# Quantised cross-attention: the exponential's bias on GpSimd, and more of the turned-weight copies on VectorE

## The edit

The bias moves from VectorE to GpSimd, as an unrolled list of 128 instructions with fixed addresses; VectorE's own wait for the maximum goes with it. Of each 16 units VectorE now copies five (1, 4, 7, 10, 13) from PSUM instead of two (2 and 9), and ScalarE eleven instead of fourteen.

```diff
-        ON_VECTOR = (2, 9)
+        ON_VECTOR = (1, 4, 7, 10, 13)
...
                 nc.gpsimd.memset(q_int[:, :, :, PARTS * D:], 0.0).then_inc(pads_ready, 1)
+
+                def shift(hp, u):
+
+                    p, j = u // B, u % B
+                    pool.wait_ge(top_ready, UNITS * hp + (u + 1))
+                    at = hp * 2 + p + j * HEADS
+                    nc.gpsimd.tensor_scalar(bias[u % 2][:], top[u % 2][:], q_neg[:, at:at + 1], LN255,
+                                            ALU.mult, ALU.add).then_inc(bias_ready, 1)
+
+                for hp in range(PAIRS):
+                    for u in range(UNITS):
+                        shift(hp, u)
...
                 def maxima(hp, u):
-                    p, j = u // B, u % B
                     dve.wait_ge(s_made, UNITS * hp + (u + 1))
                     vec.tensor_reduce(top[u % 2][:], psum[:, 2 * (u % 2) * BANK:(2 * (u % 2) + 2) * BANK], AX.X,
                                       ALU.max).then_inc(top_ready, 1)
-                    dve.wait_ge(top_ready, UNITS * hp + (u + 1))
-
-                    vec.tensor_scalar(bias[u % 2][:], top[u % 2][:], q_neg[:, bass.ds(hp * 2 + (p + j * HEADS), 1)],
-                                      LN255, ALU.mult, ALU.add).then_inc(bias_ready, 1)
```

## What the kernel has to compute

```python
q = jnp.transpose(q * scale, (0, 2, 1, 3))        # scale = 1/4
q = _fq_sym(q, axis=-1); k = _fq_sym(k, axis=-1); v = _fq_sym(v, axis=2)   # 8-bit levels
attn = jnp.einsum('bhqd,bhkd->bhqk', q, k)
attn = jax.nn.softmax(attn.astype(jnp.float32), axis=-1)
attn = _fq_unsigned(attn, axis=-1)                # row maximum / 255 is the step
out = jnp.einsum('bhqk,bhkd->bhqd', attn, v)
```

## The kernel as it stood

| | before |
|---|---|
| time, median of 3 | 1825.44 us (1822.63 to 1827.1) |
| the profiled execution's own time | 1816.57 us |
| span of the profiled execution | 1814.8 us |
| first and last start of the exponentials of the 128 units | 1404.8 and 1712.1 us |
| ScalarE busy, 1450 to 1690 us, by 50 us | 45.3, 45.9, 44.8, 45.4 us (and 36.5 of the last 40) |
| VectorE busy in the same stretches | 43.7, 40.8, 43.4, 42.9 us (and 35.4 of 40) |
| TensorE busy in the same stretches | 37.7, 34.2, 34.6, 38.2 us (and 27.7 of 40) |
| granted TensorE clock in the same stretches | 0.83, 0.85, 0.88, 0.80 (0.87) |

### Profiler output for the unedited kernel

How to read it: one execution, slowest core, us unless ns; L and a number is a source line. 1 busy time by engine, 2 the same in 40 slices (tenths; PEclk the granted TensorE clock), 3 DMA queues, 4 the chain that set the end, 5 groups by cost and what they waited for, 6 DMA issues and landing times. The chain is left out here.

```text
span 1814.8 us, 28912 instructions
## 1 busy us (share of the span) xinstructions
PE 1471.7 (81%) x10823; PEld 991.7 (55%) x10823; DVE 1108.9 (61%) x1942; ACT 852.0 (47%) x1727; POOL 459.3 (25%) x592
## 2 busy tenths in 40 slices
PE   5639999999976578889998879999995776677535
PEld 3426777778874233344445657777774444444323
DVE  4787888886425557545523233333437888888866
ACT  3435556565433245531001024343433889989734
POOL 1599989998802610000000000000001000000000
PEclk9868999998868689989999989999997788878867
DMA  2211333113110440043222410100000000000000
GB/s 91 70 34 43 83 82 83 33 46 90 36 36 15 58 72 3 2 134 101 82 87 72 144 62 24 35 23 26 32 15 18 1 2 1 0 0 0 1 1 24
DMA packets 88873, 79.80 MB, mean 44 GB/s; under 512 B 57311, under 2 KB 71775, under 8 KB 88559
## 3 DMA queue, kind: packets, MB, share of 16 engines
q1 hardware_dynamic: 88271, 78.07, 16.5%
q10 hardware_dynamic: 504, 0.41, 0.2%
HBM read 64.43 MB, written 7.47 MB: 40 GB/s over the span
## 5 line engine op out<-in xcount | busy, mean ns | idle before, releaser
L426 POOL TENSOR_TENSOR a_x_blocks<-a_x_blocks,a_xt_blocks 64x31 f32<-64x31 f32 (+15 forms) x248 | 197.2, 795 | 19.4
L421 POOL TENSOR_TENSOR a_xt_blocks<-a_l_blocks,a_x_blocks 64x31 f32<-64x31 f32 (+15 forms) x248 | 176.7, 713 | 63.1 <-DMA a_l_blocks<-delta_blocks 43.3
L2182 PE MATMUL psum<-c_xw,c_w_qkv 128*128 128x512 f32 x384 | 165.3, 593 | 0.0
L2818 ACT ACTIVATE e_e<-psum,e_bias,e_q_scale 128x1024 f32<-128x1024 f32 x128 | 156.4, 1222 | 14.7 <-DVE e_bias L2927 14.4
L2923 DVE TENSOR_REDUCE e_top<-psum 128x1 f32<-128x1024 f32 x128 | 156.2, 1220 | 8.9 <-PE psum L2704 8.4
L2672 POOL MEMSET e_k_own<- 64x1024 bf16 x4 | 3.8, 945 | 551.3 <-POOLq L62 551.1
L2716 PEld LDWEIGHTS psum<-ident_bf,e_e_big 128*128 128x128 bf16 x1024 | 71.3, 111 | 125.9 <-DVE e_e_big L2932 121.0
L2716 PE MATMUL psum<-ident_bf,e_e_big 128*128 128x128 bf16 x1024 | 95.6, 248 | 52.5 <-DVE e_e_big L2932 50.0
L2704 PE MATMUL psum<-e_k_own,e_q_t 128*128 128x512 bf16 x256 | 93.7, 455 | 35.8 <-ACT e_e L2818 32.8
L2182 PEld LDWEIGHTS psum<-c_xw,c_w_qkv 128*128 128x128 f32 x384 | 72.8, 190 | 91.2 <-issue 90.9
L2825 ACT COPY e_e_t<-psum 128x1024 bf16<-128x1024 bf16 x112 | 114.3, 1020 | 17.1 <-PE psum L2716 16.3
(11 more groups left out here) (432 smaller groups left out, 3132.6 us busy)
## 6 DMA issues: line engine op xcount, KB each, us to landing
a_alpha<-delta_alpha SPq DMA_DIRECT2D x16, 512.0 KB, 5.2
c_mix<-expert_weights SPq DMA_DIRECT2D x16, 512.0 KB, 4.0
c_aw<-expert_weights SPq DMA_DIRECT2D x16, 512.0 KB, 3.9
c_w_qkv<-in_expert_qkv SPq DMA_DIRECT2D x16, 384.0 KB, 4.5
d_w_qkv<-in_heads_qkvo SPq DMA_DIRECT2D x16, 384.0 KB, 3.2
b_stack<-b_parts SPq DMA_DIRECT2D x90, 64.0 KB
a_w_qk<-in_delta_heads SPq DMA_DIRECT2D x8, 256.0 KB, 4.0
a_w_v<-in_delta_heads SPq DMA_DIRECT2D x8, 256.0 KB, 5.8
```

Of the source, the lines that this page charges most:

```text
L421: gp.tensor_tensor(outer[here, 0:below, 0:j + 1], l_blocks[here, j, j + 1:].unsqueeze(2).broadcast_to([LANES, below, j + 1]), x_blocks[her ...
L426: gp.tensor_tensor(x_blocks[here, j + 1:, 0:j + 1], x_blocks[here, j + 1:, 0:j + 1], outer[here, 0:below, 0:j + 1], ALU.subtract).then_inc ...
L2182: mm = nc.tensor.matmul(bank[2 * kind + half][:], w_slot[p][:, kind, ct, :], xw[p][:, ct, cols(half)], start=False, stop=True, skip_group_ ...
L2818: nc.scalar.activation(e[u % 2][:], psum[:, 2 * (u % 2) * BANK:(2 * (u % 2) + 2) * BANK], ACT.Exp, bias=bias[u % 2][:], scale=q_scale[:, b ...
```

## Forecast, written ahead of the run

After the change the two-unit loop of exponential, scores, maximum and bias was to bound the attention at 1.95 us a unit; pairs fall from 38.8 to 36.4 us, eight times 2.4 makes 19 us less: 1806 us, range 1792 to 1827.

## On the chip

New time over old: 0.9912, so faster.

| | before | after |
|---|---|---|
| time, median | 1824.3 us (5 runs, 1822.25 to 1827.1) | 1804.04 us (5 runs, 1803.04 to 1814.06) |
| ratio, 95% interval | | 0.9912 (0.9888 to 0.9935) |
| the profiled execution's own time | 1816.57 us | 1814.06 us |
| first and last start of the 128 exponentials | 1404.8, 1712.14 us | 1414.68, 1709.18 us |
| between them | 307.3 us | 294.5 us |

The change makes the kernel 20 us faster. The 128 exponentials began 9.9 us later after the change, behind stages that the diff doesn't touch; in the eight traces of this study that start lies anywhere from 1400.2 to 1414.7 us.

What follows compares the result with a forecast made beforehand.

Steps and rivals of the forecast that it cites:

- The forecast of 19 us less: Whole kernel: eight pairs of heads in the quantised attention each save 2.4 us, 19 us in all.
- ScalarE alone sets the steady pace: Steady attention stretch: ScalarE, never idle, sets 2.10 us a unit; after the change neither engine's work stops 2.0 us.
- ScalarE's three copies fewer: Attention: ScalarE loses three of fourteen copies a pair, 0.90 us each, 2.7 us a pair.
- its 1.95 us: Two-unit loop of exponential, scores, maximum, bias: 3.9 us with GpSimd's bias, 1.95 us a unit.
- VectorE loses 5.8 us a pair: Attention: VectorE sheds the bias and the wait ahead of it, 0.21 + 0.15 us in each of 16 units.
- Nothing is gained where TensorE runs at a low clock: Attention stretches at low clock: TensorE alone fills over 2 us of a unit, so the change gains nothing there.
- The strongest way to the other side: VectorE's 0.68 us rounding delays GpSimd's bias 0.5 us each; loop 4.5 us, kernel about 1833 us; chance of slower 0.15.
- 36.4 us a pair: Attention: expected time of a pair after the change, keys' copies and low-clock stretches included, instead of 38.8 us.

## Looking back

### Why the prediction came out, and where a step of it did not

**The main cause of the measured outcome.** The kernel went from 1824.3 to 1804.0 us mainly because VectorE was relieved of the bias and of the wait ahead of it. With the bias moved to GpSimd alone it took 1808.9 us, 0.9928 of the kernel before on the same chip (0.9904 to 0.9953). With GpSimd still making the bias, but VectorE given back the same wait and an instruction of the same cost that nothing reads, it took 1820.4 us on another chip, 0.9985 of the kernel before there (0.9962 to 1.0008); with the instruction alone given back, without its wait, 1815.4 us, 0.9963 (0.994 to 0.9985). So by the medians some four fifths of what the moved bias gains hang on the time that VectorE no longer spends behind each maximum: 0.36 us in 96 of the units, 0.25 us in 32.

The timelines show how. In the kernel before, VectorE needs from one start to the next 1.37 us for a maximum and the wait, 0.13 us for the bias and 0.60 us for the rounding: 2.10 us a unit. ScalarE needs 1.20 us for an exponential and 0.90 us for a copy: also 2.10 us. When VectorE has a copy besides, ScalarE has one less and could start its next exponential early, but VectorE can't have the maximum ready. Without the bias VectorE needs 1.74 us and is there sooner. Two exponentials in a row with no copy of ScalarE's between them, at full clock, in the kernel before:

```profile
1569.11 1.21 ACT L2818 ACTIVATE e_e<-psum,e_bias,e_q_scale 128x1024 f32<-128x1024 f32 x1
1569.50 1.22 DVE L2923 TENSOR_REDUCE e_top<-psum 128x1 f32<-128x1024 f32 x1
...
1570.88 0.21 DVE L2927 TENSOR_SCALAR e_bias<-e_top,e_q_neg 128x1 f32<-128x1 f32 x1 [0.15 <-DVE e_top L2923]
...
1571.23 1.20 ACT L2818 ACTIVATE e_e<-psum,e_bias,e_q_scale 128x1024 f32<-128x1024 f32 x1 [0.83 <-DVE e_bias L2927]
```

and the same two units of the same pair with the bias alone moved, also at full clock:

```profile
1566.30 1.31 ACT L2830 ACTIVATE e_e<-psum,e_bias,e_q_scale 128x1024 f32<-128x1024 f32 x1
1566.30 1.22 DVE L2934 TENSOR_REDUCE e_top<-psum 128x1 f32<-128x1024 f32 x1
...
1567.62 0.26 POOL L2681 TENSOR_SCALAR e_bias<-e_top,e_q_neg 128x1 f32<-128x1 f32 x1 [1.84 <-DVE e_top L2934]
...
1568.02 1.20 ACT L2830 ACTIVATE e_e<-psum,e_bias,e_q_scale 128x1024 f32<-128x1024 f32 x1 [0.32 <-POOL e_bias L2681]
```

The maximum starts 0.39 us behind the exponential before and together with it here; from the maximum's start to the next exponential's it is 1.7 us in both. So the interval is 2.12 us before and 1.72 us here. The heads come in eight pairs of 16 units. In the mean of pairs two to seven this interval is 2.05 us before, 1.67 us with the bias alone moved, 2.01 us with VectorE's load put back and 1.73 us with the instruction alone put back.

That interval is 0.4 of the 1.2 us that such a pair gained from the moved bias (39.0 to 37.8 us). Another 0.4 us stand behind the copy of the next pair's queries. There two intervals take 5.89 us together at full clock in both kernels, but before the change the granted clock fell in them in four of six pairs, and they took 6.5 to 6.9 us; with the bias alone moved it fell in one of six, and they took 6.07 us. The moved bias thus also came with a higher granted clock, 0.89 in the mean from the first exponential to the last against 0.84. The clock by itself is not the gain: with VectorE's load put back, and with each bias made twice, it was 0.88, and the exponentials took 308.6 and 310.6 us. What made it fall less often, these runs don't show.

**The forecast of 19 us less, to 1806 us, with a range of 1792 to 1827.** Right by the medians, 20 us less. The stretch from the first exponential to the last shrank by 12.8 us in the two traces. That the total comes so near is in part luck, since a step of its sum didn't come about.

**The step that failed: ScalarE alone sets the steady pace, and with less work on both engines the steady pace rises to 1.95 or 2.0 us a unit.** It did not come about: the steady stretch took 2.14 us a unit at full clock after the change, 2.10 before. ScalarE's three copies fewer, counted at 2.7 us a pair, brought nothing by themselves: given to VectorE with the bias left where it was, the kernel took 1827.1 us, ratio 1.0018 (0.9999 to 1.0038). VectorE stood at 2.10 us a unit as well, and the forecast read ScalarE's lack of idle time but not VectorE's. After the change neither engine's own work fills the 2.14 us; every three units a chain through VectorE and one bias of 0.64 us closes in 6.42 us. The forecast reckoned such a late bias only as a way to the other side and left it out of its 1.95 us. On top of the moved bias the copies may be worth some microseconds (1808.9 to 1804.0 us, exponentials over 298.95 and 294.5 us), but the intervals of the two overlap.

**VectorE loses 5.8 us a pair.** Right for the six pairs of the loop, 0.36 us from start to start in each of 16 units; in the first and the last pair, whose code has fixed addresses, it is 0.25 us a unit, 4.0 us. The wait is 0.23 or 0.11 us of it, the instruction 0.13.

**Nothing is gained where TensorE runs at a low clock.** Not borne out: the one pair with a mean granted clock of 0.82 after the change took 37.6 us against 39.7 us of the pair at 0.83 before, 2.1 us less, while the pairs at 0.95 and 0.96 differ by 1.1 us. A pair mixes stretches at either clock, and these are single pairs; what a stretch at low clock gains by itself stays open.

**The strongest way to the other side: VectorE's rounding holds GpSimd's small instruction up, 0.5 us in each bias.** The mechanism is real and its size per event right: 0.27 us became 0.64 to 0.78 us in 36 of 36 biases that began inside a rounding. It is in 45 of 128 biases, 36 that began inside a rounding and nine just ahead of one, not in all; 40 others began inside VectorE's copy from PSUM and took 0.27 us. The forecast for it, about 1833 us, supposed all. That the loop has this little slack was shown by making each bias twice: 1825.3 us, the whole gain gone. Letting VectorE wait for the bias, so that no bias meets a rounding, took the whole gain too: 1820.5 us.

**36.4 us a pair.** The measured 37.3 us in pairs two to seven is 0.9 us more, and the kernel before had 39.0 us there instead of the 38.8 reckoned from. So the traces show 1.7 us a pair less, where the sum had 2.4.

### What to carry to other kernels

When two engines run without idle time at the same pace, neither can make up a disturbance, and taking work from one alone may pay or not: add up start-to-start times, waits included, for both, and see which one gets slack from the change. A gain may then leave the steady stretch as it is and lie in the disturbed ones. A tiny dependent instruction costs a full engine more than itself, since the wait ahead of it counts too (here 0.13 us and 0.11 to 0.23 us). Moved to an idle engine it paid here even at twice its duration, but only as long as its lateness stayed within the slack of the loop: look at what holds it up there, and test a remedy before trusting it, as ordering the two cost more than the hold-up.

### What the runs showed of the hardware

- A VectorE rounding of 128x1024 from SBUF to SBUF (0.69 us for 1024 elements a partition) holds up a GpSimd instruction that begins during it until 0.12 to 0.14 us after its end: 36 of 36 after the change, 29 of 29 with the bias alone moved. A VectorE copy of the same size from PSUM (0.68 us) doesn't: 40 of 40 biases begun in one took 0.27 us. The Trainium skill, page "SBUF — State Buffer", section "Who interferes with whom", has the rule that a VectorE instruction in a two-port mode and a GpSimd instruction fully block each other, the one that issued first going on. The trace agrees with one half of that rule, a bias begun during a rounding being held up. Of the other half, a rounding held up by a bias, these records show nothing in the roundings' lengths: the 30 that began during a bias took 0.69 to 0.71 us, against 0.68 to 0.71 of all, and a bias that began 0.02 or 0.03 us ahead of the rounding was itself the one held up.
- A wait for VectorE's own maximum ahead of the next instruction moved that instruction's start from 1.14 to 1.25 us behind the maximum's in code with fixed addresses, and to 1.37 us in a loop whose register gives the operand's address. Without the wait the loop's start was 1.14 us too. The Trainium skill, page "VectorE: DVE Perf Modes", section "The DRAIN you can't avoid", has a series of eight copies in which semaphores between them added nothing; here the wait added 0.11 to 0.23 us, and the measurement decides for this case.
- A 128x1 multiply and add took 0.27 us on GpSimd undisturbed and 0.21 us on VectorE, where VectorE's next instruction started 0.13 us after it.
